# The order of GpSimd's first sends to the experts: batch by batch, not place by place

## The diff under test

The first sends are put in another order. Before, places 0 and 1 of batch 0 went first, then place 0 of batches 1 to 3, then place 1 of batches 1 to 3, then place 2 of all batches. After, place 2 of batch 0 follows its places 0 and 1 (behind the normalization's small operations), then come places 0 and 1 of batch 1, of batch 2 and of batch 3, and then place 2 of batches 1 to 3. Places 3 to 7 stay as they are. The number of sends is the same.

```diff
             sends(0, 0)
             sends(0, 1)
             scale_and_shift(2, NB - 1)
-            for k in range(2):
-                for b in range(1, NB):
+            sends(0, 2)
+            for b in range(1, NB):
+                for k in range(2):
                     sends(b, k)
             for k in range(2, TOP):
                 pool.wait_ge(e_xT_ready, NT * (k - 2) + 2)
-                for b in range(NB):
+                for b in range(1 if k == 2 else 0, NB):
                     sends(b, k)
```

## The program it belongs to

```python
x = x + quantized_linear(layernorm(x), ...)      # 4 batches
x = x + lut_ffn(layernorm(x), ...)
x = x + state_space_scan(ctx, layernorm(x), ...)
# the experts, on x normalized once more
probs = softmax(x @ gate_w)                      # 2048 x 32
w, sel = top_k(probs, 8)                         # 8 experts for each token
slot = expert * C + pos                          # each expert has C = 1024 rows of its own
xg = x_pad[t_slot].reshape(E, C, H)              # rows gathered by expert
y = einsum(silu(xg @ w_gate) * (xg @ w_up), w_down)
out = zeros.at[t_slot].add(w_slot * y)           # and added back to their tokens
```

## Baseline

| what | us |
|---|---|
| median of 3 runs (lowest, highest) | 1888.23 (1886.31, 1891.99) |
| the profiled execution's own time | 1889.96 |
| its span in the profile | 1888.2 |
| busy PE, DVE, ACT, POOL | 1535.6, 1311.7, 910.4, 794.1 |
| the 128 sends (L1464): busy, mean of one | 130.7, 1.021 |

### Profiler output for the unedited kernel

The page is one execution under the profiler, slowest core; times in us unless marked ns, Lnnn a source line. Parts: engine busy times, 40 slices in busy tenths (PEclk is TensorE's granted clock), DMA queues, the critical chain, the costliest instruction groups (busy, mean ns, idle before and its releaser), DMA issues. The chain is left out here.

```text
span 1888.2 us, 26253 instructions
## 1 busy us (share of the span) xinstructions
PE 1535.6 (81%) x9320; PEld 1311.2 (69%) x9328; DVE 1311.7 (69%) x1918; ACT 910.4 (48%) x1579; POOL 794.1 (42%) x477
## 2 busy tenths in 40 slices
PE   5858778676528987996898799647899999999895
PEld 3445355454428976895797699646789998989785
DVE  6677586786569999999999998624445555555452
ACT  3444546445234444345444444414556666666563
POOL 1010000010054456446555553367735766762555
PEclk9878788887759988997998899859999999999998
DMA  7988799985582591384369146359999999999875
GB/s 211 342 282 269 279 322 369 334 270 170 182 312 106 180 350 62 127 301 192 107 229 345 62 143 232 152 213 341 385 360 232 252 265 253 260 252 232 214 171 76
DMA packets 187941, 445.46 MB, mean 236 GB/s; under 512 B 41616, under 2 KB 43664, under 8 KB 177568
## 3 DMA queue, kind: packets, MB, share of 16 engines
q1 hardware_dynamic: 115040, 283.37, 44.3%
q0 software_dynamic: 31760, 74.48, 16.8%
q10 hardware_dynamic: 41008, 85.89, 12.6%
HBM read 246.77 MB, written 205.28 MB: 239 GB/s over the span
## 5 line engine op out<-in xcount | busy, mean ns | idle before, releaser
L1438 POOL TENSOR_TENSOR mix_st<-mix_Bb,mix_du 128x2048 f32<-128x2048 f32 x64 | 293.4, 4584 | 268.0 <-DVE mix_st L2158 255.5
L2150 DVE TENSOR_TENSOR_SCAN mix_st<-mix_YY,mix_st 128x512 f32<-128x512 f32 x256 | 311.7, 1218 | 46.6 <-POOL mix_st L1438 24.2
L1856 ACT ACTIVATE mix_YY<-mix_dt,mix_A 128x512 f32<-128x512 f32 x256 | 176.9, 691 | 275.0 <-DVE mix_st L2150 270.9
L1482 POOL DMA_INDIRECT out_x<-moe_ys,moe_meta x130 | 211.6, 1628 | 192.7 <-ACT moe_ys L1982 82.0
L1603 PE MATMUL mix_G<-mix_xThi,mix_wup 128*128 128x256 f32 x1408 | 271.4, 290 | 15.8 <-issue 14.9
L1603 PEld LDWEIGHTS mix_G<-mix_xThi,mix_wup 128*128 128x128 f32 x1408 | 230.3, 198 | 18.9 <-issue 17.5
L1764 PE MATMUL mix_Dp<-moe_xhi,moe_whi 128*128 128x288 f32 x768 | 233.4, 304 | 0.9 <-DVE moe_wlo L2254 0.8
L1764 PE MATMUL mix_Dp<-moe_xlo,moe_whi 128*128 128x288 f32 x768 | 227.5, 296 | 0.0
L1764 PE MATMUL mix_Dp<-moe_xhi,moe_wlo 128*128 128x288 f32 x768 | 227.5, 296 | 0.0
L1629 PE MATMUL mix_YY<-mix_ident,mix_st 128*128 128x128 f32 x1024 | 144.7, 296 | 89.7 <-DVE mix_st L2158 89.7
L2264 DVE TENSOR_TENSOR moe_xlo<-mix_G,moe_xhi 128x512 fp32r<-128x512 f32 (+1 forms) x160 | 102.0, 638 | 164.5 <-ACT moe_xhi L1945 161.4
(11 more groups left out here) (216 smaller groups left out, 3059.8 us busy)
## 6 DMA issues: line engine op xcount, KB each, us to landing
x_by_expert<-front_zeros ACTq DMA_DIRECT2D x16, 4480.0 KB, 23.4
mix_wup<-w_halves SPq DMA_DIRECT2D x44, 1024.0 KB, 5.6
moe_raw<-in_ew SPq DMA_DIRECT2D x32, 1280.0 KB, 8.3
moe_xt<-x_by_expert SPq DMA_DIRECT2D x128, 256.0 KB, 8.5
mix_wdn<-w_halves SPq DMA_DIRECT2D x44, 512.0 KB, 6.4
front_idx<-in_idx SPq DMA_DIRECT2D x44, 384.0 KB, 8.9
w_halves<-front_wst SPq DMA_DIRECT2D x44, 384.0 KB, 7.8
mix_Bb<-bc_rows SPq DMA_DIRECT2D x16, 1024.0 KB, 9.6
```

Source lines behind the costliest of these rows:

```text
L1438: nc.gpsimd.tensor_tensor(st[:, g % STBUF, :, :], Bb[:, q, :, :], du[:, k % 2, :].unsqueeze(1).to_broadcast([P, NG, S]), ALU.mult).then_in ...
L1482: pool.indirect_dma_start(out=out_rows, out_offset=bass.IndirectOffsetOnAxis(ap=meta[0:rows, e % MBUF, j, 0:1].bitcast(U32), axis=0), in_= ...
L1856: nc.scalar.activation(dA, dt[:, k % 2, :], ACT.Exp, scale=A[:, c, m:m + 1]).then_inc(da_ready, 1)
L2150: nc.vector.tensor_tensor_scan(r, dA, r, 0.0, ALU.mult, ALU.add).then_inc(scanned, 1)
```

## Expected

The prediction took GpSimd's indirect sends to bound the time where the change acts. Later places come 9.8 us earlier, and TensorE with them: 1888.2 - 9.8 = 1878.4 us; it predicted 1878.5 us, range 1874 to 1886.

## Measured

The edit saved 0.51% of the run time.

| what | before | after |
|---|---|---|
| median of 5 runs, us | 1888.23 | 1877.82 |
| lowest, highest | 1886.31, 1891.99 | 1876.67, 1882.36 |
| ratio, 95% interval | | 0.9949 (0.9928 to 0.9970) |
| the profiled execution's own time | 1889.96 | 1882.36 |
| its span | 1888.2 | 1880.3 |

The account below looks back on a forecast made before the run.

Parts of the forecast that it names:

- the sends of places 2 to 7 set the pace: GpSimd's indirect sends, about 1.28 us each one behind the other, set when experts' tiles load; TensorE still waits 2.12 us at expert 6.
- The rival reading: From the experiments: at expert 1's first tile, sooner tiles bring the gain, TensorE's wait falling from 6.61 to 0.51 us; no chance given.
- The sum, 9.8 us earlier at place 3: Place 2's remaining twelve sends end at 1274.4 us, where sixteen ended at 1284.2, so every later place comes 9.8 us earlier.
- Three costs: GpSimd before place 3: place 0 complete 3.2 us later, a new 2.5 us gap before place 2, a 2.1 us stall kept.
- place 1 would be complete 7 us earlier: Place 1's sends, landed for expert 1's load: complete at about 1258.5 us, 7 us earlier than before.
- The way to no gain: Places 2 to 7: DMA engines set the pace, longer landings lose the lead, ending at 1891 us; within 0.3% given 0.12.
- the lead reaches the end: TensorE from expert 6 on is nearly always busy, so what the sends gain by then, 9.8 us, should reach the end.

## Looking back

### Why the prediction was right

The main cause of the gain of 9.6 us (the ratio 0.9949; median 1877.82 us, not 1888.23) is that GpSimd's 128 sends end earlier, since the change lets them run through the time in which GpSimd had waited for batches 2 and 3 to be placed (3.36 and 9.29 us idle before). The last send ended 7.9 us earlier, counted from the first (176.7 us, not 184.6). With the whole change kept, but GpSimd held up by 8.7 us of small operations ahead of the sends of place 3 (the fourth of a token's eight destination rows, counted from 0), the last send ended after 184.5 us and the kernel was back at 0.9990 of the time before. With the wait ahead of place 2 taken away as well, the last send ended after 170.0 us and the kernel went to 0.9925 (0.9913 to 0.9938), in time not clear of the change's 0.9928 to 0.9970.

- **That the sends of places 2 to 7 set the pace** held: TensorE waited more than 2 us for tiles of each of the experts 2 to 6, before and after. The rival reading, that TensorE's 6.61 us wait for expert 1 was the gain, fell twice: with only place 2 of batch 0 sent early that wait stayed (6.42 us) and the kernel gained 6.4 us; with place 3 delayed the wait was nearly gone (1.13 us), and so was the gain (1.9 us, with an interval that holds zero).
- **The sum, 9.8 us earlier at place 3,** was a little too large: 8.35 us (70.88 after the first send, not 79.23). Three costs were a little under-sized, and they overlap, so they don't add up to the miss of 1.45 us. Place 0 was complete 3.9 us later than before, not 3.2. The gap in front of place 2 was 3.45 us, not 2.5. The send beside VectorE's subtraction lost 2.8 us (3.73 less 0.97), where 2.1 was kept as a loss, and this is part of what made place 0 late.
- **That place 1 would be complete 7 us earlier** was wrong: its load came 2.8 us earlier. The last of its sends ended at 1257.97 us and the load was issued at 1263.67, 5.7 us later, where it had been 2.1. In all four kernels with places 0 and 1 batch by batch it was 5.5 to 5.7 us, with expert 0's five tiles loaded at the same time; whether these slowed the landing was not tried. It cost next to nothing, since TensorE then waited 0.51 us for it.
- **The way to no gain, that the DMA engines set the pace and longer landings eat the lead,** happened in small. From the first send of place 7 to expert 6's load passed 5.5 us, not 5.1, and from that load to the transposition of expert 6's third tile 14.9 us, not 14.1. With half a microsecond lost among the sends of places 3 to 7, TensorE's lead there was 6.5 us and not 8.35.
- **That the lead reaches the end** held. At a load that SyncE issues 532 us after the first send before, and 526 after, when TensorE had been full for some 300 us, the lead was 6.6 us. The predicted 1878.5 us is close to the measured 1877.82, but that close is luck: the trace carries 6.6 us to that load, and the ratio says 9.6 with an interval from 5.7. The rest of the span from that load took between 143.7 and 152.7 us in the six profiles, though TensorE was busy for 124.7 to 126.1 us of it in all of them. That is a scatter as large as the gain, what makes it was not looked into, and where within the interval the true gain lies stays open.

### What to carry to other kernels

When one engine issues a long string of transfers that all must go out before a later stage can run, look at its idle time before the string becomes gapless: that is what a new order can win, and work that is ready belongs in those gaps, even if it delays the first item by a few microseconds. To tell which of two earlier arrivals counts, delay one of them by a known time and keep the other early: here 8.7 us ahead of place 3 took the gain away while expert 1's tiles stayed early. And look for the wait that the new order moves into view, here the 3.45 us ahead of place 2: without it the last send ended another 6.7 us earlier.

### What the runs showed that was not expected

A send is held beside a VectorE operation that it doesn't depend on. The timeline of VectorE after shows the subtraction that runs in that stretch, three operations that follow one another:

```profile
1241.41 2.94 DVE L2255 TENSOR_TENSOR moe_wlo<-moe_raw,moe_whi 128x768 fp32r<-128x768 f32 x3
```

The send that started at 1241.47 beside it ended at 1245.20, 0.85 us after this block (1244.35). In the profile of before the numbers were 1244.25 and 1243.40, again 0.85 us, and with places 0 and 1 alone put batch by batch 1245.62 and 1244.77, 0.85 us. In the two other kernels with a held send (place 2 of batch 0 early; place 3 delayed) it was 0.86 us. Where the phase was another, without the wait at place 2, a send began 0.07 us ahead of the block and took 0.97 us, and the next, which began during the second of the three operations, took 1.45 us. The timeline of VectorE there, that second operation:

```profile
1241.00 0.94 DVE L2256 TENSOR_TENSOR moe_wlo<-moe_raw,moe_whi 128x768 fp32r<-128x768 f32 x1
```

It ended at 1241.94 us, and the send at 1242.79, once more 0.85 us later, while the third operation still ran. So the same block cost 2.8, 2.1 and 0.5 us by when the sends happened to fall; why a send that began during the first operation was held through all three, and this one only through the second, was not tried. No run took the block away. The Trainium skill, "SBUF — State Buffer", section "SBUF: two separate sides", has a rule for it: a VectorE operation with two SBUF inputs and a GpSimd operation that reads SBUF exclude each other for whole instructions. The held sends agree with that, since each ends a fixed time after a whole operation. The send that began 0.07 us ahead of the block doesn't show it: it and the first operation ran side by side for their usual 0.97 and 0.94 us.
